# Graph network on one core: the second layer's node outputs move behind relu and squares on ScalarE, and its row spreading moves ahead of the row masks on VectorE

### What does this kernel compute?

```python
# one of the three layers; relu behind each, LayerNorm behind the first two
q = x @ Wq + bq;  k = x @ Wk + bk;  v = x @ Wv + bv;  e = edge_attr @ We
alpha = sum(q[dst] * (k[src] + e)) / sqrt(D)
w = segment_softmax(alpha, dst)
x = relu(segment_sum((v[src] + e) * w[:, None], dst) + x @ Ws + bs)
# behind the three layers
x = layernorm(x0 + log_softmax(x))
# the fourth layer: segment_softmax attention with 4 heads, no edge features
x = layernorm(x + agg @ Wo)
```

### Which lines change?

In the second layer alone, VectorE calls `spread(g + 2)` between `weighted_values(g)` and `row_masks(g - 1)`; before, it called it behind `sums(g)`. ScalarE calls `node_final(g - lo + 1)` behind `relu(g)` and `square(g)`; before, it called it ahead of them, behind `values(g - 1)`. The operations and their waits are the same.

```diff
 # ScalarE's loop
                         if l < 3 and lo <= g - back < hi:
                             values(g - back)
-                        if l == 1 and 0 <= g - lo + 1 < BLOCKS:
-                            node_final(g - lo + 1)
                         if l < 3 and lo <= g < hi:
                             relu(g)
                         if l < 2 and lo <= g < hi:
                             square(g)
+                        if l == 1 and 0 <= g - lo + 1 < BLOCKS:
+                            node_final(g - lo + 1)
 ...
 # VectorE's loop
                         if lo <= g < hi:
                             weighted_values(g)
+                        if l == 1 and lo <= g + 2 < hi:
+                            spread(g + 2)
                         if lo <= g - back < hi:
                             row_masks(g - back)
                         if lo <= g < hi:
                             sums(g)
 ...
-                        if l > 0 and lo <= g + 2 < hi:
+                        if l > 1 and lo <= g + 2 < hi:
                             spread(g + 2)
```

### What does the profiler show before the change?

One profiled execution on the slowest core, in us unless ns is written; L12 is line 12 of the kernel. 1 busy time (PEld: TensorE's weight loads), 2 busy tenths in 40 slices (PEclk: granted clock), 3 DMA queues, 4 the chain that ended last, 5 costly groups with the idle time before them and its releaser, 6 DMA issues. The chain is left out here.

```text
span 3386.5 us, 45261 instructions
## 1 busy us (share of the span) xinstructions
PE 2093.8 (62%) x11023; PEld 1586.9 (47%) x11023; DVE 2724.2 (80%) x8406; ACT 1811.7 (53%) x6175; POOL 2298.3 (68%) x2371
## 2 busy tenths in 40 slices
PE   6646786788888477777756666763544444444442
PEld 1125565666666366666635555552433333333331
DVE  8976796999999788888869999996877767667775
ACT  0015686888888578888848888885111111111111
POOL 7776777766666277777457666652777777777774
PEclk8867897988888688888878888886666666666665
DMA  3149954555555355655534333431111111111110
GB/s 63 25 105 267 249 179 135 158 154 153 154 154 149 98 166 176 180 175 174 155 84 114 111 110 110 111 104 50 52 46 46 49 49 47 46 46 46 46 43 18
DMA packets 413499, 372.13 MB, mean 110 GB/s; under 512 B 259419, under 2 KB 265807, under 8 KB 413237
## 3 DMA queue, kind: packets, MB, share of 16 engines
q1 hardware_dynamic: 335501, 295.73, 28.9%
q0 software_dynamic: 75520, 73.10, 10.1%
q10 hardware_dynamic: 2216, 0.42, 0.1%
HBM read 206.51 MB, written 167.29 MB: 110 GB/s over the span
## 5 line engine op out<-in xcount | busy, mean ns | idle before, releaser
L554 POOL DMA_INDIRECT T<-rows,rowL x784 | 749.2, 956 | 251.1 <-issue 233.4
L554 POOL DMA_INDIRECT T<-x_and_rows,src_i x392 | 379.2, 967 | 184.8 <-issue 117.7
L554 POOL DMA_INDIRECT T<-rows,rowF x392 | 372.3, 950 | 186.0 <-issue 109.3
L554 POOL DMA_INDIRECT x<-in_x,dst_i x392 | 398.7, 1017 | 137.3 <-issue 133.0
L557 POOL DMA_INDIRECT out<-yout,out_i x392 | 389.1, 992 | 133.9 <-issue 118.5
L742 PE MATMUL psKV<-wkv,fT 128*128 128x128 f32 x2352 | 389.1, 316 | 0.0
L1306 DVE SCALAR_TENSOR_TENSOR XS<-XS,cont,V 128x64 f32<-128x64 f32 x1173 | 335.4, 286 | 40.5 <-DVE acc L1343 0.2
L742 PEld LDWEIGHTS psKV<-wkv,fT 128*128 128x128 f32 x2352 | 328.8, 216 | 82.1 <-issue 82.1
L1343 DVE SCALAR_TENSOR_TENSOR acc<-acc,ex,prod 128x64 f32<-128x64 f32 x1173 | 335.8, 286 | 36.9
L727 PE MATMUL psQ<-wq,xT 128*128 128x128 f32 x1568 | 319.1, 368 | 7.9 <-ACT xT L924 7.9
L727 PEld LDWEIGHTS psQ<-wq,xT 128*128 128x128 f32 x1568 | 280.5, 268 | 58.1 <-issue 48.9
(11 more groups left out here) (297 smaller groups left out, 5561.9 us busy)
## 6 DMA issues: line engine op xcount, KB each, us to landing
acc_rows<-acc SPq DMA_DIRECT2D x196, 256.0 KB, 2.5
rows<-yout SPq DMA_DIRECT2D x147, 256.0 KB, 2.1
V<-rows SPq DMA_DIRECT2D x147, 256.0 KB, 3.2
rows<-nval SPq DMA_DIRECT2D x96, 256.0 KB, 2.7
S<-rows SPq DMA_DIRECT2D x96, 256.0 KB, 3.9
T<-in_edge_attr SPq DMA_DIRECT2D x81, 256.0 KB
T<-in_edge_attr SPq DMA_DIRECT2D x66, 224.0 KB
T<-rows,rowL POOLq DMA_INDIRECT x784
```

Of the source, the lines that this page charges most:

```text
L554: nc.gpsimd.indirect_dma_start(tile, None, table, bass.IndirectOffsetOnAxis(index, 0)).then_inc(semaphore, 16)
```

### How long did it take before?

| | us |
|---|---|
| median of 3 runs | 3395.15 |
| lowest and highest | 3384.15, 3411.99 |
| profiled execution, its own time | 3388.29 |
| span of the profiled execution | 3386.5 |
| VectorE busy over the span | 2724.2 (80%) |
| GpSimd busy | 2298.3 (68%) |
| TensorE busy (matmul) | 2093.8 (62%) |
| ScalarE busy | 1811.7 (53%) |

### Faster or slower?

| | before | after |
|---|---|---|
| median of 9 runs each, us | 3385.79 | 3429.10 |
| lowest and highest, us | 3382.54, 3411.99 | 3422.88, 3449.55 |
| profiled execution, its own time, us | 3388.29 | 3449.35 |
| span of the profiled execution, us | 3386.5 | 3447.6 |
| second layer in the profile, us | 554.5 | 595.0 |

What follows compares the result with a forecast made beforehand. It took one loop through VectorE and ScalarE to bound each second-layer block: 12.1 us against 10.5, 1.6 us more in each of 48 blocks, 77 us on top of 3395 us. Forecast 3470 us, range 3430 to 3515.

Steps and rivals of the forecast that it cites:

- the pace before: VectorE in the second layer before the change: 38 blocks in 400 us, 10.5 us each.
- the early spread: VectorE, spread ahead of the row masks: covers their wait, 0.46 us a block over 49 blocks, 22 us at most.
- The new wait: VectorE at the scan, about 4 us behind the sums: exponentials come later, so the weighted values wait; no separate size.
- the sum for the loop: One block through both engines, spread and node outputs included: 12.1 us against 10.5, 1.6 us more in each of 48 blocks.
- the move of the node outputs on ScalarE: Node outputs between relu and exponentials on ScalarE, 2.65 us: said to cost more than the covered wait could gain.
- sums to relu: Loop term for VectorE's sums, after which ScalarE can start relu: 2.59 us.
- relu to exponentials, node outputs in between: Loop term on ScalarE: 3.11 us from relu's start to the exponentials', plus 2.65 us for node outputs.
- exponentials to scan: Loop term from ScalarE's exponentials to VectorE's scan: 0.23 us, plus some 0.1 us estimated for handoffs.
- scan to sums, spread in between: Loop term on VectorE: 0.86 us from the scan to the sums, plus 2.53 us for the spread.
- an earlier turn of the spread rows: Spread rows turned earlier in the changed second layer: may take some time away; no size given.
- the starting point: Time of the kernel before, from which the forecast counted: 3395 us.
- Keys and values: Queries, keys and values start later in the changed second layer, which may add some time; no size given.

### Why the direction was right and the size and the blame were not

**The cause of the slowdown.** Between one block's masks and the next block's there is a loop through both engines. In the changed kernel it runs from the masks through VectorE's sums, then ScalarE's relu, squares, node outputs (2.65 us), evacuations and exponentials, then VectorE's weighted values and the whole spread (2.52 us) to the next masks. With both spread and node outputs in it the loop takes 11.49 us, longer than the 10.66 us of a block before (first to last of the 49 blocks' outputs started 1178.2 to 1692.1 us; less the 2.3 us from the first to the last of 8 operations, over 48 blocks). That is 0.83 us in each of 48 blocks, 40 us, and the second layer grew from 554.5 to 595.0 us. Taking either one out, or half of one, undoes it: with the spread put back the ratio to the kernel before is 1.0016 [0.9988, 1.0044], with the node outputs put between the row scales and the scaled values, where ScalarE had waited for the masks, 0.9979 [0.9957, 1.0001], and with only half of the spread ahead of the masks 0.9923 [0.9887, 0.9958], though in the profile of that kernel TensorE had its full clock besides. Where in the loop the node outputs stand matters little: in their old place ahead of relu, with the spread early, they lengthen another branch (masks, scaled values, node outputs, relu, squares, row statistics, weighted values, spread), and a block takes 11.37 us.

**What the prediction had right.** VectorE set most of the pace before (10.05 to 10.10 us for a block without its wait ahead of the masks, 10.66 us in the mean), and the early spread covered its wait ahead of the masks, 17.4 us in 400 us before and 1.3 us after. The new wait is the one it named, VectorE's for the exponentials (32.5 us in 400 us), and the change is slower. The direction was no luck: the sum for the loop held both the spread and the node outputs.

**The step that failed: which half costs.** The prediction booked the early spread as a gain of at most 22 us, and the move of the node outputs on ScalarE as the cost. With the spread moved alone, node outputs in their old place, the kernel took 3434.2 us against 3390.9 us, ratio 1.0125 [1.0078, 1.0173], and the second layer grew by 32.6 us, most of the 40.5 us of the whole change; the move of the node outputs alone made no difference beyond the noise (3.6 us in the layer). Ahead of the masks the spread covers a wait on VectorE, but it also delays the masks, and ScalarE's scaled values and all behind them wait for these: with the spread alone moved ScalarE idled 68.8 us in 400 us for the masks, after the whole change 53.1 us, and 11.4 us before. In the old order the spread lay beside ScalarE's work; in the new one ScalarE stands idle for part of it. Only with the node outputs moved into that idle time was the early spread a gain, of 10.9 us in the layer.

The change closed VectorE's gap ahead of the masks, and the time rose by 1.2%, because what was put into the gap lay in a loop. The Trainium skill (Perfetto Trace Analysis, Optimization Strategy) advises, once it is known which engine to speed up, to find its gaps, to see what blocks it there, and to make that start sooner or finish faster. The change did not do that, it put work into the gap, so no run here tests this advice.

**The term that was mis-sized.** The prediction added the loop up term by term, 12.1 us against 11.49 us measured:

| term | predicted us | measured us |
|---|---|---|
| sums to relu | 2.59 | 2.56 |
| relu to exponentials, node outputs in between | 3.11 + 2.65 | 5.27 |
| exponentials to scan | 0.23 + 0.1 | 0.25 |
| scan to sums, spread in between | 0.86 + 2.53 | 3.41 |

All but the second hold to 0.1 us. The 3.11 us from relu to exponentials held ScalarE's waits for TensorE. Before, 0.88 us passed between the starts of the first two evacuations:

```profile
1481.98 0.59 ACT L924 COPY xT<-psX 128x512 f32<-128x512 f32 x1
...
1482.86 0.59 ACT L915 COPY fT<-psT 128x512 f32<-128x512 f32 x1 [0.29 <-PE psT L696]
```

In the changed kernel the spread comes earlier and the node outputs stand ahead of the evacuations, TensorE has turned the rows by then, and the same two starts lie 0.46 us apart:

```profile
1484.13 0.56 ACT L924 COPY xT<-psX 128x512 f32<-128x512 f32 x1
...
1484.59 0.57 ACT L915 COPY fT<-psT 128x512 f32<-128x512 f32 x1
```

The prediction said that an earlier turn of the spread rows may take some away, and left it in the sum. A smaller part of the error is the pace before: 38 blocks counted in a window of 400 us gave 10.5 us, the whole layer gives 10.66 us. So 1.6 us a block became 0.83 us, and 77 us became 40 us. The rest is the starting point: the prediction added to 3395 us, the median of three runs, where nine runs gave 3385.79 us. The median came out at 3429.1 us, 0.9 us below the range; from 3395 us the measured 43 us would have reached 3438 us, inside it.

**Keys and values.** The prediction left open whether their later start adds something. VectorE did wait 15.3 us in 400 us for them, but the scans stayed 11.5 us apart with and without this wait, so it took its time from the wait for the exponentials and added nothing.

### What carries over to other kernels?

Before filling an engine's gap, follow what stands behind the filled-in work on the other engines: work put ahead of a handoff delays the engine that waits for it. Write out the loop from a handoff of one block to the same handoff of the next, through both engines and through each branch, and move no more into it than fills it up to the busiest engine's own time; here eight steps of the spread lengthened the second layer by 40.5 us, and four shortened it by 16.3 us (with TensorE at a higher clock). And when durations are added up from a trace, take out the waits that the change itself removes.

### What had not been expected of the hardware

With half of the spread moved, TensorE was granted its full clock over the whole stretch. The windows view of that kernel and then of the kernel before, 1250 to 1650 us: busy time of each engine, granted clock, share of the DMA engines, GB/s.

```profile
1250.00:1650.00 400.00, 260.60 (x1835) 209.13 (x1833) 360.05 (x1133) 327.18 (x977) 302.78 (x320) 1.00 0.65 181
```

```profile
1250.00:1650.00 400.00, 303.72 (x1772) 242.72 (x1770) 347.60 (x1096) 321.75 (x947) 295.29 (x312) 0.84 0.59 174
```

It is 1.00, 2.4 GHz throughout, against a mean of 0.84 before, where the stretch mixes the two levels of 1.2 and 2.4 GHz; the bias matmul of the queries is seen in the changed kernel at 0.38 us (1484.74 us) and at 0.60 us (1496.24 us). What made the difference was not tested. The changed kernel's pace did not depend on it: its scans stayed 11.5 us apart over both.

The kernel before did depend on it. These rows are of two neighbouring blocks; ScalarE copies the queries ahead of the row scales, and the masks wait for those.

```profile
1483.07 1.16 PE L727 MATMUL psQ<-wq,xT 128*128 128x128 f32 x8
...
1484.26 0.58 ACT L929 COPY qs<-psQ 128x512 f32<-128x512 f32 x1 [0.22 <-PE psQ L727]
...
1485.98 0.16 DVE L1384 TENSOR_TENSOR rmask<-rstd,own 128x8 f32<-128x8 f32 x1
...
1493.56 2.08 PE L727 MATMUL psQ<-wq,xT 128*128 128x128 f32 x8
...
1495.67 0.58 ACT L929 COPY qs<-psQ 128x512 f32<-128x512 f32 x1 [1.35 <-PE psQ L727]
...
1496.69 0.17 DVE L1384 TENSOR_TENSOR rmask<-rstd,own 128x8 f32<-128x8 f32 x1 [0.54 <-issue]
```

The eight matmuls of the queries took 1.16 us at a granted clock of 1.00, and VectorE did not wait ahead of the masks; they took 2.08 us at 0.50, and it waited 0.54 us. The same holds for all of the 400 us: in the 15 of 38 blocks without this wait they took 1.16 us, and their masks came 10.05 to 10.10 us behind those of the block before; in 18 of the 23 blocks with it they took 1.26 to 2.08 us, and in the other five the eight matmuls ahead of them, which turn the gathered rows, took 1.91 or 1.92 us, against 1.04 us at full clock. The 17.4 us that the change set out to cover thus come with TensorE's lower clock. That is why the 10.22 us of a block with half of the spread moved, all at 1.00, can't be put down to the order alone.
